# Grouped-query probabilities split on GpSimd and ScalarE, turned by DMA transposes and mixed as three f16 products

**Trace summary.** How to read it: one execution, slowest core, us unless ns; L and a number is a source line. 1 busy time by engine, 2 the same in 40 slices (tenths; PEclk the granted TensorE clock), 3 DMA queues, 4 the chain that set the end, 5 groups by cost and what they waited for, 6 DMA issues and landing times.

```text
span 250.0 us, 5381 instructions; the slowest of 8 cores (230.1 to 250.0 us)
## 1 busy us (share of the span) xinstructions
PE 226.8 (91%) x1960; PEld 175.6 (70%) x1960; DVE 175.2 (70%) x362; ACT 155.8 (62%) x424; POOL 101.4 (41%) x118
## 2 busy tenths in 40 slices
PE   0699999999989999758999999999999999989991
PEld 0447778889967997424876766577697879669980
DVE  2568987887868789899667684556747743687683
ACT  2877678988989795977774667665485441312220
POOL 6300109224840525167964499634482041111310
PEclk9999999999999999988888888888888888888887
DMA  7997898993009455191000014006400000000000
GB/s 129 301 347 249 240 349 290 310 311 142 0 3 246 156 154 186 32 261 44 3 1 3 0 35 156 0 0 169 151 0 3 0 3 0 0 3 3 21 4 21
DMA packets 8665, 27.02 MB, mean 108 GB/s; under 512 B 1088, under 2 KB 1856, under 8 KB 8512
## 3 DMA queue, kind: packets, MB, share of 16 engines
q1 hardware_dynamic: 8640, 26.68, 34.7%
HBM read 26.42 MB, written 0.26 MB: 107 GB/s over the span
## 4 chain that ended last, share of the span: by engine, by line
PE 72%; issue 10%; DVE 6%; POOL 5%; ACT 3%; DMA 2%; SPq 0%; DVEq 0%; POOLq 0%
PE ps L76 11%; PE ps L77 11%; PE ps L78 11%; PE ps L1489 7%; PE ps L1505 7%; PE ps L675 6%; PE ps L1471 3%; PE ps L535 3%; PE ps L657 3%; DMA columns<-in_columns 2%; PE ps L1033 2%; PE ps L1392 2%; PE ps L993 2%; DVE x_residual L1722 2%; PE ps L298 1%
## 5 line engine op out<-in xcount | busy, mean ns | idle before, releaser
L76 PE MATMUL ps<-xT_parts,oss_weights_then_experts 128*128 128x128 f16 x184 | 35.2, 232 | 0.0
L78 PE MATMUL ps<-xT_parts,oss_weights_then_experts 128*128 128x128 f16 x184 | 35.2, 232 | 0.0
L77 PE MATMUL ps<-xT_parts,oss_weights_then_experts 128*128 128x128 f16 x184 | 35.2, 232 | 0.0
L1687 POOL TENSOR_TENSOR retention_then_experts<-gqa_weights,retention_then_experts 128x512 f16<-128x512 f32 (+1 forms) x10 | 10.1, 1011 | 41.9 <-ACT retention_then_experts L1681 41.9
L270 DVE SCALAR_TENSOR_TENSOR oss_weights_then_experts<-staging_ring,oss_weights_then_experts 128x768 f16<-128x768 f32 (+1 forms) x23 | 23.8, 1041 | 2.6 <-ACT oss_weights_then_experts L259 2.6
L288 POOL TENSOR_TENSOR small<-small,neghalf 128x1 f32<-128x1 f32 x12 | 6.7, 561 | 44.9 <-DVE small L283 44.9
L259 ACT ACTIVATE oss_weights_then_experts<-staging_ring 128x768 f16<-128x768 f32 (+1 forms) x23 | 20.7, 916 | 2.9 <-PE ps L675 2.4
L1722 DVE SCALAR_TENSOR_TENSOR x_residual<-ps,retention_then_experts,x_residual 128x256 f32<-128x256 f32 x34 | 16.4, 484 | 7.2 <-PE ps L78 5.8
L1456 POOL TENSOR_TENSOR oss_keys_values_then_gqa<-oss_keys_values_then_gqa,keys_and_tables 128x1024 f32<-128x1024 f32 x8 | 17.0, 2126 | 10.1 <-DVE keys_and_tables L1451 10.1
L76 PEld LDWEIGHTS ps<-xT_parts,oss_weights_then_experts 128*128 128x128 f16 x184 | 19.2, 104 | 1.2 <-DVE work L508 1.0
L628 POOL TENSOR_TENSOR work<-work,small 128x512 f32<-128x512 f32 x8 | 10.1, 1256 | 24.1 <-DVE small L623 24.1
(11 more groups left out here) (258 smaller groups left out, 716.2 us busy)
## 6 DMA issues: line engine op xcount, KB each, us to landing
staging_ring<-in_piece SPq DMA_DIRECT2D x22, 512.0 KB, 9.0
staging_ring<-in_piece SPq DMA_DIRECT2D x17, 384.0 KB, 4.2
gqa_weights<-in_piece SPq DMA_DIRECT2D x8, 512.0 KB, 8.2
oss_weights_then_experts<-in_piece SPq DMA_DIRECT2D x4, 512.0 KB, 8.7
gqa_weights<-in_ret_weights SPq DMA_DIRECT2D x1, 1024.0 KB, 19.2
x_residual<-in_x SPq DMA_DIRECT2D x2, 128.0 KB, 2.9
ctxT_raw<-in_piece SPq DMA_DIRECT2D x1, 256.0 KB, 4.4
out<-x_residual SPq DMA_DIRECT2D x2, 128.0 KB, 1.7
```

What stands on the lines that cost most here:

```text
L76: nc.tensor.matmul(out, a[0], b[0], start=start, stop=False, skip_group_check=True)
L77: nc.tensor.matmul(out, a[0], b[1], start=False, stop=False, skip_group_check=True)
L78: return nc.tensor.matmul(out, a[1], b[0], start=False, stop=stop, skip_group_check=True)
```

**Timings so far.**

| | before |
|---|---|
| time, median (lowest to highest) | 255.55 us (254.75 to 257.57) |
| span of the profiled execution, slowest core | 250.0 us |
| spans of the cores | 230.1 to 250.0 us |
| granted TensorE clock by core (0 to 7) | 0.893, 0.890, 0.985, 0.995, 0.893, 0.894, 0.995, 0.989 |
| PE busy | 226.8 us (91%) |
| DVE, ACT, POOL busy | 175.2, 155.8, 101.4 us |
| DMA | 27.02 MB, queue q1 34.7% of 16 engines |

**Computes.**

```python
q = rope(rms_norm((x @ wq).reshape(B, L, 16, 128)))
k = concat([rms_norm(ctx @ wk_ctx), rope(rms_norm(x @ wk))], axis=1)   # 4 KV heads
v = concat([ctx @ wv_ctx, x @ wv], axis=1)                            # 256 keys
scores = einsum('blhd,bmhd->bhlm', q, repeat(k, 4)) * scale + causal_mask
probs  = softmax(scores, axis=-1)
out    = einsum('bhlm,bmhd->blhd', probs, repeat(v, 4))
x = x + out.reshape(B, L, 2048) @ wo
```

**Change tried.** In grouped-query attention the values are kept as two f16 halves (ScalarE writes the high one, VectorE the low one). GpSimd scales the probabilities as before; ScalarE then writes their high f16 half, GpSimd the low one, and two DMA transposes per unit, issued by SyncE, turn the halves (128 by 1024 f16 each, 256 KB) into `pT`, which has two buffers. The halves have one buffer: those of a unit are written after both transposes of the unit before have landed. TensorE transposes no probabilities; the mix is six f16 matmuls of 512 columns. The transposed queries move from bank 5, shared with the mix, to bank 6. The calls of all engines and the loads stand in a new order, through the whole program; of these only the sync queue's later part and TensorE's part from the second retention to the last unit are shown.

```diff
+        self.ffn_home = sb("ffn_weights_then_probs", [P, 6 * SLOT // 4], F32)
+        self.ffn_w = Bump(self.ffn_home).take([P, 6 * SLOT], F8)
 
...
-    Q_BANK, S_BANK, T_BANK, P_BANKS, C_BANK, O_BANK = 2, 3, 5, (6, 7), 5, 7
+    Q_BANK, S_BANK, T_BANK, C_BANK, O_BANK = 2, 3, 6, 5, 7
...
-        self.s_pT, self.s_pread = (sem("gqa_probs_" + t) for t in ("T", "read"))
+        self.s_phi, self.s_plo = (sem("gqa_probs_" + t) for t in ("hi", "lo"))
+        self.s_pT = [sem(f"gqa_probs_transposed{i}") for i in range(2)]
...
+        self.s_vhi, self.s_v = sem("gqa_values_hi"), sem("gqa_values")
         kv, w, late = Bump(c.kv), Bump(c.work), Bump(c.late)
         self.kT, self.v = [], []
         for _ in SEQ:
             self.kT.append(kv.pair([P, KVH, KEYS]))
-            self.v.append(kv.take([P, 2, KVN], F32))
+            self.v.append(kv.pair([P, 2, KVN]))
         self.probs = [kv.take([P, REP, KEYS], F32) for _ in range(2)]
-        self.pT, self.qT, self.mix = kv.take([P, 2, W1], F32), kv.pair([P, W1]), kv.take([P, W1], F32)
+        first, self.qT, self.mix = kv.pair([P, 2 * REP, S]), kv.pair([P, W1]), kv.take([P, W1], F32)
+        self.halves = Bump(c.ffn_home).pair([P, REP, KEYS])
         self.turn, self.swap = ([w.take([P, REP, HD], F32) for _ in range(2)] for _ in range(2))
         self.squares = w.take([P, REP, HD], F32)
+        self.pT = [first, [w.take([P, 2 * REP, S], F16), Bump(c.ctx_raw).take([P, 2 * REP, S], F16)]]
...
-        self.c.nc.scalar.activation(self.v[b][:, own, :], self.c.bank(bank), ACT.Copy, scale=1.0 / WS).then_inc(self.s_v, 1)
+        self.c.nc.scalar.activation(self.v[b][0][:, own, :], self.c.bank(bank), ACT.Copy, scale=1.0 / WS).then_inc(self.s_vhi, 1)
+
+    def dve_value(self, dve, n):
+        b, own, _, bank = self.JOBS[n]
+        dve.wait_ge(self.s_vhi, n // 2 + 1)
+        self.low(self.v[b][1][:, own, :], self.c.bank(bank), self.v[b][0][:, own, :], 1.0 / WS, self.s_v)
 
     def act_key_squares(self, act, n):
         j, bank = n // 2, self.JOBS[n][3]
             pool.wait_ge(self.s_rope, 2 * (u - 2))
         self.c.nc.gpsimd.tensor_tensor(self.qrms[u % 3], qss, self.c.neghalf[:, 0:REP], ALU.pow).then_inc(self.s_qrms, 1)
 
-    def pe_transpose_queries(self, pe, u):
+    def pe_transpose_queries(self, pe, u, ffn):
         pe.wait_ge(self.s_rope, 2 * u + 2)
-        if u >= 3:
-            pe.wait_ge(self.s_cread, u - 2)
-        elif u:
+        if u:
             pe.wait_ge(self.s_qlo, u)
         else:
-            self.wait_keys(pe, 0, 1)
+            pe.wait_ge(ffn.s_gside, B * ffn.UNITS)
         for i in range(REP):
             ins = self.c.nc.tensor.transpose(self.c.bank(self.T_BANK)[:, i * S:(i + 1) * S], self.turn[u % 2][:, i, :], self.c.ident[:, :])
         ins.then_inc(self.s_qT, 1)
     def act_exp(self, act, u, f):
         act.wait_ge(self.s_max, 2 * u + f + 1)
         if u >= 2:
-            act.wait_ge(self.s_pT, 2 * u - 2)
+            act.wait_ge(self.s_plo, u - 1)
         if u:
             act.wait_ge(self.s_rinv, u)
         for j in range(2):
...
         p = self.probs[u % 2]
         self.c.nc.gpsimd.tensor_tensor(p, p, self.rinv.unsqueeze(2).to_broadcast([P, REP, KEYS]), ALU.mult).then_inc(self.s_p, 1)
 
-    def pe_transpose(self, pe, u, i, ffn):
-
-        c = self.c
-        pe.wait_ge(self.s_p, u + 1)
-        if i and u:
-            pe.wait_ge(c.s_add[(u - 1) // KVH], ADDED[4] + (u - 1) % KVH + 1)
-        elif u:
-            pe.wait_ge(self.s_pread, 2 * u - 1)
-        elif i:
-            pe.wait_ge(ffn.s_ob, B)
+    def wait_transposed(self, engine, u):
+        engine.wait_ge(self.s_pT[u % 2], 32 * (u // 2 + 1))
+
+    def act_probs_hi(self, act, u, ffn):
+        act.wait_ge(self.s_p, u + 1)
+        if u:
+            self.wait_transposed(act, u - 1)
         else:
-            pe.wait_ge(ffn.s_gside, B * ffn.UNITS)
-        for h in range(REP):
-            ins = c.nc.tensor.transpose(c.bank(self.P_BANKS[i])[:, h * S:(h + 1) * S], self.probs[u % 2][:, h, i * S:(i + 1) * S],
-                                        c.ident[:, :])
-        ins.then_inc(self.s_pT, 1)
-
-    def act_probs(self, act, u, i):
-        act.wait_ge(self.s_pT, 2 * u + i + 1)
+            act.wait_ge(ffn.s_o, B * ffn.UNITS)
+        self.c.nc.scalar.copy(flat(self.halves[0]), flat(self.probs[u % 2])).then_inc(self.s_phi, 1)
+
+    def pool_probs_lo(self, pool, u):
+        pool.wait_ge(self.s_phi, u + 1)
         if u:
-            act.wait_ge(self.s_c, u)
-        self.c.nc.scalar.copy(self.pT[:, i, :], self.c.bank(self.P_BANKS[i])).then_inc(self.s_pread, 1)
+            self.wait_transposed(pool, u - 1)
+        self.c.nc.gpsimd.tensor_tensor(flat(self.halves[1]), flat(self.probs[u % 2]), flat(self.halves[0]), ALU.subtract).then_inc(self.s_plo, 1)
+
+    def sp_transpose(self, sp, u, part, cross):
+        sp.wait_ge((self.s_phi, self.s_plo)[part], u + 1)
+        if u >= 2:
+            sp.wait_ge(self.s_c, u - 1)
+        else:
+            sp.wait_ge(cross.s_o, cross.UNITS)
+        sp.dma_start_transpose(self.pT[u % 2][part], flat(self.halves[part])).then_inc(self.s_pT[u % 2], 16)
 
     def pe_mix(self, pe, u):
         b, g = divmod(u, KVH)
-        pe.wait_ge(self.s_pread, 2 * u + 2)
+        self.wait_transposed(pe, u)
         self.wait_values(pe, b, 1)
-        pe.wait_ge(self.s_qlo, min(u + 3, self.UNITS))
         if u:
             pe.wait_ge(self.s_cread, u)
+        else:
+            self.wait_keys(pe, 0, 1)
+        pT = [p.rearrange("p (h i) s -> p h i s", i=2) for p in self.pT[u % 2]]
         for i in range(2):
-            ins = self.c.nc.tensor.matmul(self.c.bank(self.C_BANK), self.v[b][:, i, g * HD:(g + 1) * HD], self.pT[:, i, :],
-                                          start=i == 0, stop=i == 1, skip_group_check=True)
+            ins = split_product(self.c.nc, self.per_head(self.C_BANK), [v[:, i, g * HD:(g + 1) * HD] for v in self.v[b]],
+                                [p[:, :, i, :] for p in pT], i == 0, i == 1)
         ins.then_inc(self.s_c, 1)
 
     def act_mix(self, act, u):
             act.wait_ge(self.s_o, u)
         self.c.nc.scalar.copy(self.mix, self.c.bank(self.C_BANK)).then_inc(self.s_cread, 1)
 
-    def pe_project(self, pe, u):
+    def pe_project(self, pe, u, ffn):
         c, g = self.c, u % KVH
         pe.wait_ge(self.s_cread, u + 1)
+        if u:
+            pe.wait_ge(c.s_add[(u - 1) // KVH], ADDED[4] + (u - 1) % KVH + 1)
+        else:
+            pe.wait_ge(ffn.s_ob, B)
         c.wait_loaded(pe, GO[g])
         w = c.parts[GO[g]][0].rearrange("p (a n) -> p a n", a=REP)
         for h in range(REP):
...
+        c.load_piece(sp, MOE + 9)
+        gqa.sp_transpose(sp, 0, 0, cross)
+        gqa.sp_transpose(sp, 0, 1, cross)
+        c.load_piece(sp, MOE + 10)
+        ret.load_projection(sp, 1)
+        gqa.sp_transpose(sp, 1, 0, cross)
+        gqa.sp_transpose(sp, 1, 1, cross)
+        c.load_piece(sp, MOE + 12)
         c.load_piece(sp, MOE + 11)
+        ret.load_projection(sp, 3)
+        gqa.sp_transpose(sp, 2, 0, cross)
+        gqa.sp_transpose(sp, 2, 1, cross)
+        c.load_piece(sp, MOE + 13)
+        gqa.sp_transpose(sp, 3, 0, cross)
         c.load_piece(sp, MOE + 14)
+        gqa.sp_transpose(sp, 3, 1, cross)
+        c.load_piece(sp, MOE + 16)
         c.load_piece(sp, MOE + 15)
+        gqa.sp_transpose(sp, 4, 0, cross)
+        gqa.sp_transpose(sp, 4, 1, cross)
+        gqa.sp_transpose(sp, 5, 0, cross)
+        gqa.sp_transpose(sp, 5, 1, cross)
+        gqa.sp_transpose(sp, 6, 0, cross)
+        gqa.sp_transpose(sp, 6, 1, cross)
+        gqa.sp_transpose(sp, 7, 0, cross)
+        gqa.sp_transpose(sp, 7, 1, cross)
         moe.store(sp)
...
# TensorE's queue, from the scores of unit 1
-        gqa.pe_scores(pe, 1)
+        gqa.pe_transpose_queries(pe, 2, ffn)
         ret.pe_scores(pe, 1, 1)
-        gqa.pe_transpose_queries(pe, 2)
-        gqa.pe_transpose(pe, 0, 0, ffn)
         ret.pe_mix(pe, 1)
-        gqa.pe_transpose(pe, 0, 1, ffn)
         ret.pe_sums(pe, 1)
+        gqa.pe_scores(pe, 2)
         ret.pe_out(pe, 1)
+        gqa.pe_transpose_queries(pe, 3, ffn)
         gqa.pe_mix(pe, 0)
-        gqa.pe_scores(pe, 2)
-        gqa.pe_transpose_queries(pe, 3)
         gqa.pe_x(pe, 1)
-        gqa.pe_project(pe, 0)
         gqa.pe_queries(pe, 4, ffn)
-        gqa.pe_transpose(pe, 1, 0, ffn)
         gqa.pe_job(pe, 6, cross, ffn)
-        gqa.pe_transpose(pe, 1, 1, ffn)
+        gqa.pe_job(pe, 7, cross, ffn)
         gqa.pe_scores(pe, 3)
+        gqa.pe_project(pe, 0, ffn)
         gqa.pe_mix(pe, 1)
         gqa.pe_queries(pe, 5, ffn)
-        gqa.pe_transpose(pe, 2, 0, ffn)
-        gqa.pe_transpose_queries(pe, 4)
-        gqa.pe_project(pe, 1)
-        gqa.pe_job(pe, 7, cross, ffn)
-        gqa.pe_transpose(pe, 2, 1, ffn)
+        gqa.pe_transpose_queries(pe, 4, ffn)
+        gqa.pe_project(pe, 1, ffn)
+        gqa.pe_mix(pe, 2)
         gqa.pe_keys(pe, 6)
```

(140 more changed lines are left out.)

543 lines of the change are left out of this document (245 added, 298 removed).

**Estimate beforehand.** TensorE was taken as the bound where the change acts: 1.65 us less per unit, 13 us over eight, of which 9 kept after waits, the new order giving or taking a few. Forecast 246.5 us, 8 in 10 between 238 and 262.

**Outcome.** Slower: a run takes 4.7% more time than it did.

The kernel after takes 266.64 us (median; 264.35 to 270.98) beside 255.15 us of the kernel before (254.39 to 257.57): a ratio of 1.047, 95% interval 1.040 to 1.053. It is slower by 11.5 us.

A forecast was written before the change was run, and what follows sets the result against it.

The forecast's parts named there:

- TensorE as the bound: From 150 to 175 us TensorE is busy for all 25.00 us; the change takes 1.65 us per unit off it.
- High half, low half, transposes: New steps per unit: ScalarE's high half 1.2 us, GpSimd's low half about 2.13, a DMA transpose 4.4 to landing.
- The strongest way to end slower: DMA transposes at 6.5 us each: a unit needs over 14 us, 3.4 more than now, the kernel about 275 us.
- Some of the 13 us is lost to waits, so I keep 9: Of 13 us saved on TensorE over eight units, waits take some because transposes nearly fill the pace; 9 us remain.
- 10 us per unit by buffers: With one buffer of halves a unit needs 1.2 + 4.4 + 4.4 = 10 us, beside 10.8 us per unit before.
- 10 free in these 25: From 150 to 175 us GpSimd had 10 us free; the change gives it 17 us more in all.
- The new order may give or take a few more: In the rest of the program, the new order of calls and loads may add or save a few us.

The follow-up runs named there:

- the old front: Changed kernel with all engines' calls and the loads up to the first sequence's grouped-query attention in the order of before: 253.61 us beside 251.88 of before.
- best-placed old order: Kernel before's order with the new calls put in, first unit's low half one call earlier, second unit's transposes ahead of one weight load: 249.67 us beside 251.88.

**Why the prediction was wrong.**

The prediction was 246.5 us, faster with a chance of 0.67. The kernel got slower, 266.64 us beside 255.15.

**The main cause.** The new order of the calls and loads costs about 12 us, and the changed stage, which should have paid for it, gains less than one on the cores that set the time. There, at the same mean granted clock of 0.894, the span grew from 250.0 to 262.3 us. Of these 12.3 us, 6.1 arise before the second sequence's retention, where the program computes nearly the same as before (VectorE also writes low halves of values), 5.2 in that retention, and 1.8 in the tail; in the changed stage the first sequence's part lost 2.0 and the second's gained 2.8. That most of it is the order's shows when the order is put back, on cores near full clock. Putting it back in the front alone brought the front's end from 122.3 to 117.2 us and the span from 252.3 to 247.4. Putting it back throughout, with the same halves, transposes and products, brought the retention from 25.5 to 18.6 us and the tail from 30.2 to 28.0. Of the 6.9 us of the retention some 2 belong to the clock: TensorE ran at 0.80 in the new order there and at 1.00 in the old, and the kernel before takes 20.2 us at 0.81 and 18.4 at 1.00. The rest, 5 us, is the order.

**Near full clock the mechanism costs more than the order.** With the old order throughout and two new calls well placed, a core at 0.977 took 244.7 us, beside 230.1 of the kernel before at 0.985. These 14.6 us are the mechanism's, 12.2 of them in the changed stage. The new order adds 7.6 more (252.3 us): it makes the stage 6.2 us shorter and the rest 13.8 us longer. At a clock of about 0.9 the mechanism costs next to nothing: in the old order with the low half on VectorE, cores at 0.895 to 0.911 took 247.5 to 250.3 us, beside 250.0 of the kernel before at 0.894 (where in the span the clock fell differs). The whole times need the same care. The old order throughout took 249.7 us and the old front 253.6, beside 251.9 of the kernel before, but cores at 0.89 set that last figure, and the other two had no core below 0.936. Without such cores the kernel before took 236.3 us there, and 238.8 on a chip where all its cores ran at 0.956 to 0.982.

**TensorE as the bound: right of the kernel before, and what it saves too.** In the changed stage TensorE was busy for 82.1 of 82.2 us. The prediction took 1.04 us of transposes and 2.17 us of f32 mix per unit off, and added six products of 0.26 us; the six products stand in the chain at 0.26 us each. That makes 13 us over eight units, and TensorE's busy time in the stage fell by 11.3.

**High half, low half, transposes: right in size.** ScalarE's high half took 1.05 us (expected 1.2), GpSimd's low half 2.13 in the median, 2.21 in the mean (expected 2.13), a transpose 3.1 us to its landing (expected 4.4). The low half came out by luck: the row behind it, 2.13 us, is a mean of GpSimd passes of 1.89 us and of some that VectorE held up to 2.52. The strongest way to end slower, transposes of 6.5 us each, did not come about: single ones took up to 5.2 us here. Its sum was off too, as 3.4 us more per unit makes about 283 us and not 275.

**"Some of the 13 us is lost to waits, so I keep 9": wrong.** The stage kept 0.8 us. TensorE's idle time rose from 0.1 to 10.6 us and ate the 11.3 us of work saved. The step compared a pace, 10 us per unit by buffers with 10.8 before, and took the time between for free. In the kernel after, the waits are not for the transposes, which the new order hides but for one wait of 1.4 us on one core. Two waits of 5.0 us together are for norms that VectorE finished late behind GpSimd passes, and GpSimd, which was nowhere in the stage's chain before, is 14.2 of its 81.4 us, and 25.6 of 74.3 on a core near full clock. In the old order the transposes are waited for as well. What a unit has to wait for is a road through queues in fixed order: probabilities scaled on GpSimd, high half on ScalarE, low half again on GpSimd, two issues on SyncE, 3.1 us of transpose. In the best-placed old order it is, for one unit read from the timeline, 6.6 us from the start of the high half to the mix, and TensorE waited 12.7 us for transposes in all. GpSimd, with "10 free in these 25", was busy for 32 to 33 of about 40 us: its free time did not lie where it was asked for. With the low half cut to 8 of 1,024 columns in the new order, the stage took 67.0 to 69.9 us instead of 74.3 on cores near full clock, beside 68.3 of the kernel before. So at that clock GpSimd's low half alone is about the whole loss of 6 us that the stage has in the new order.

**The clock hides part of this.** Busy all the time, TensorE took 68.3 us for the stage before at a clock of 1.00, and 82.2 at 0.81. The new stage takes 74.3 us near full clock and 81.4 at about 0.81. The same change is a loss of 6.0 us on one core and a gain of 0.8 on another. The prediction worked its saving out at 0.81, where the cores are that set the time, and this was the favourable case.

**"The new order may give or take a few more": the step that cost most.** It was a term of the sum, entered at nothing with "a few" either way and no row behind it, and it measured about 12 us on the cores that set the time. A hint stood in the diff: the order changes through the whole program, also where no computation does.

**Placement.** In the old order, one low half moved by one call and two transposes moved ahead of one weight load took the kernel from 260.3 to 249.7 us (the kernel before beside them: 252.4 and 251.9). TensorE's waits for transposes, from the retention to the stage's end, fell from 21.8 us to 13.6 on the same core of both, and the longest from 8.3 to 3.9. The 10.6 us between the two kernels are more than the 9 that the change was forecast to bring.

**What stays open.** Which calls or loads of the front cost the 5 to 6 us: GpSimd's early calls alone gave nothing back, nor did the old calls or the old loads alone; the front ended at 126.6 to 132.3 us, at 123 to 130 and at 127 to 138, beside 122 to 125 after. Which calls cost the 5 us of the retention and the 2 of the tail was not tried one by one. Why TensorE is granted about 0.8 in the retention of the new order on all eight cores (0.76 to 0.80), and 1.00 there on all eight in the best-placed old order with the same mechanism, was not settled either. Nor was the best-placed old order seen on a core at 0.89.

**What to carry to other kernels.**

When work leaves the bounding engine for a road over several others, add up the road from the last input to the first use, queue by queue, with each engine's place in its fixed order; an engine's idle time in a window is no measure of it. A reordering of the whole program is a term of its own: price it on the parts that compute the same, and measure it there, by cutting both traces at the same events. And compare at equal granted clock: the stage that TensorE bound went from 68.3 us at full clock to 82.2 at 0.81, the changed one, bound elsewhere, from 74.3 to 81.4, so one change can win on one core and lose on the next.

**What the runs showed of the hardware.**

A GpSimd pass over SBUF can hold up a VectorE operation on SBUF that starts during it. The timeline of core 5 of the kernel after, GpSimd's line and VectorE's:

```profile
149.71 2.12 POOL L1483 TENSOR_TENSOR ffn_weights_then_probs<-oss_keys_values_then_gqa,ffn_weights_then_probs 128x1024 f16<-128x1024 f32 x1
```

```profile
149.78 2.20 DVE L296 TENSOR_SCALAR x_normed<-x_residual,small 128x256 f32<-128x256 f32 x1 [0.69 <-POOL small L292]
```

The normalization takes 0.41 us alone and 2.20 us here, to the end of the GpSimd pass that began 0.07 us before it. This lies on the road of the norm, since TensorE waits for its result: 5.0 us in two waits between 125 and 225 us, beside one of 1.1 us before. In the kernel before the reverse is seen: GpSimd's scaling took 2.52 us instead of 1.89 where a VectorE pass over SBUF was under way when it began (three of eight). VectorE operations that read PSUM kept their length beside the same GpSimd passes (0.68 us for a turn of queries). The Trainium skill, "SBUF — State Buffer", section "Who interferes with whom", says that GpSimd shares one pair of ports with VectorE, which a VectorE instruction takes in its two-port modes or with two inputs in SBUF, and that whoever issues first keeps it while the other blocks fully. These rows agree, in both directions; in which mode the normalization ran they do not show.

A DMA transpose of 128 by 1024 f16 from SBUF to SBUF took 3.1 us from issue to landing, of which SyncE is busy 1.22 us. That is the median of sixteen on core 5 of the kernel after, whose slowest took 3.6 us, in a stretch with weight loads; single ones took up to 5.2 us on other cores, and up to 6.8 in the old order with well-placed calls. The Trainium skill, "VectorE: DVE Perf Modes", section "The three transpose paths", has 1,309 ns for one bf16 block of 128 by 128 by this path; as an estimate from it, eight blocks one after another would be 10.5 us, and the trace shows eight in one instruction in less than a third of that, so the measurement decides.
